# Loading the first group of x through two queues, with new instruction orders

## The edit

SP loads the first half of x's first group (64 partitions) and ACT the second half, as the first instruction of its queue. Both count on the same semaphore, for which DVE waits as before. ACT issues the first fold's weights and the columns behind that load. The turns of all four computing engines are replaced; of the tensor ones the first differences are shown, and the others change in the same manner.

```diff
-            def samples(g, dst, src, signal, swapped=False):
-                for r, o in pairs_of(g, src, swapped):
+            def samples(g, dst, src, signal, swapped=False, halves=slice(0, 2)):
+                for r, o in pairs_of(g, src, swapped)[halves]:
                     sp.dma_start(dst[r, g * PAIRS:(g + 1) * PAIRS, :], o).then_inc(signal, 16)
...
-            samples(0, x_n, x, ld_x[0])
+            samples(0, x_n, x, ld_x[0], halves=slice(0, 1))
...
+            act.dma_start(x_n[D0:P, 0:PAIRS, :], x[0:G].rearrange("(p b) l c -> b l p c", b=2)[1]).then_inc(ld_x[0], 16)
             act.dma_start(fold_w[:, 0:N_QK], wts_d[:, 0:N_QK]).then_inc(ld_qk, 16)
             act.dma_start(cols[:], cols_d).then_inc(ld_cols, 16)
...
     tensor=(
-        (0, 1), (6, 2), (0, 2), (1, 2), (6, 1), (1, 1), (0, 1), (1, 1), (6, 1), (2, 2), (1, 1), (2, 2), (1, 3), (2, 2), (1, 2), (3, 2), (2, 2),
+        (0, 1), (6, 2), (0, 2), (1, 1), (0, 1), (1, 2), (6, 1), (1, 1), (6, 1), (2, 2), (1, 1), (2, 2), (1, 3), (2, 2), (1, 1), (2, 1), (3, 2),
...
     scalar=(
-        (0, 1), (1, 1), (2, 3), (0, 1), (2, 2), (3, 2), (2, 3), (3, 1), (1, 3), (3, 2), (2, 3), (3, 1), (2, 2), (3, 1), (4, 1), (2, 1), (3, 2),
+        (0, 1), (1, 1), (0, 1), (2, 6), (3, 2), (2, 2), (1, 1), (3, 1), (1, 2), (3, 2), (2, 1), (3, 1), (2, 3), (3, 1), (2, 1), (3, 1), (2, 1),
...
```

More of the change, by code:

```diff
@@ L108 @@
     tensor=(
[12 rows of a table removed]
[12 rows of a table added]
     ),
     scalar=(
[8 rows of a table removed]
[8 rows of a table added]
     ),
     gpsimd=(
-        (0, 1), (1, 7), (0, 1), (1, 29), (2, 1), (1, 2), (2, 2), (1, 4), (2, 2), (1, 1), (2, 1), (1, 21), (2, 1), (3, 7), (2, 6), (3, 1), (2, 2),
-        (3, 1), (2, 4), (3, 5), (2, 1), (3, 2), (2, 1), (3, 6),
+        (0, 1), (1, 8), (0, 1), (1, 28), (2, 1), (1, 4), (2, 3), (1, 2), (2, 1), (1, 1), (2, 1), (1, 21), (2, 1), (3, 7), (2, 6), (3, 1), (2, 2),
+        (3, 2), (2, 4), (3, 4), (2, 2), (3, 8),
     ),
     vector=(
[12 rows of a table removed]
[12 rows of a table added]
     ),
```

## What the kernel has to compute

```python
# layer 0: norm over a whole sample, 8 heads of cross attention, key length 64 wide
mu = mean(input, axis=(1, 2)); var = var(input, axis=(1, 2))
xn = (input - mu) * rsqrt(var + EPS) * gamma + beta
q = Wq @ xn + bq ; k, v = Wkv @ context + bkv
att = softmax((q * scale) @ (k * scale)) ; out = Wo @ (att @ v) + bo ; x = input + out
# layer 1: RWKV block (token shift, decay, a scan over 64 steps, group norm, gated feed-forward)
# layer 2: self attention, cross attention (16 heads of 16, masked), MLP of 1024 with gelu
# layer 3: one-head attention over the context, added with the weight alpha
```

## Where the time went without the edit

| | |
|---|---|
| median of 3 runs | 350.29 us (350.09 to 350.52) |
| profiled execution | 351.08 us, span of its slowest core (core 3) 349.3 us |
| spans of the 8 cores | 344.3 to 349.3 us |
| PE busy | 304.7 us, 87% of the span |
| DVE, ACT, POOL busy | 218.4, 179.6, 123.0 us |
| chain that ended last | PE 66%, DVE 16%, ACT 7%, issue 6%, DMA 2% |

### One profiled run, no edit

How to read it: one execution, slowest core, us unless ns; L and a number is a source line. 1 busy time by engine, 2 the same in 40 slices (tenths; PEclk the granted TensorE clock), 3 DMA queues, 4 the chain that set the end, 5 groups by cost and what they waited for, 6 DMA issues and landing times.

```text
span 349.3 us, 6455 instructions; the slowest of 8 cores (344.3 to 349.3 us)
## 1 busy us (share of the span) xinstructions
PE 304.7 (87%) x2430; PEld 223.1 (64%) x2430; DVE 218.4 (63%) x489; ACT 179.6 (51%) x488; POOL 123.0 (35%) x128
## 2 busy tenths in 40 slices
PE   2698999999799999999986999976798679797893
PEld 2575676676447777755554678835576557586781
DVE  1456655643756368989765559998758975484103
ACT  2059788877567566636932344426134444363342
POOL 6035644554353734242430430051027711450200
PEclk9999999999999999999998999996999989999998
DMA  8998920000000000000000000000000000000001
GB/s 174 280 286 221 339 65 3 1 2 0 2 0 2 2 2 0 2 0 3 0 3 0 0 2 0 2 2 0 3 0 2 3 0 2 2 0 2 0 0 63
DMA packets 6511, 12.82 MB, mean 37 GB/s; under 512 B 3408, under 2 KB 5584, under 8 KB 5968
## 3 DMA queue, kind: packets, MB, share of 16 engines
q1 hardware_dynamic: 6192, 11.96, 12.2%
q10 hardware_dynamic: 288, 0.44, 0.5%
HBM read 11.87 MB, written 0.52 MB: 35 GB/s over the span
## 4 chain that ended last, share of the span: by engine, by line
PE 66%; DVE 16%; ACT 7%; issue 6%; DMA 2%; SPq 1%; POOL 1%; DVEq 0%; ACTq 0%; POOLq 0%
PE psum L476 10%; PE psum L499 9%; PE psum L517 8%; PE psum L534 6%; PE psum L540 5%; PE psum L788 4%; PE psum L795 3%; PE psum L642 3%; ACT p L883 3%; DVE av L1350 2%; PE psum L470 2%; PE psum L482 2%; DMA fold_w<-in_wts_dram 2%; PE psum L757 2%; PE psum L528 1%
## 5 line engine op out<-in xcount | busy, mean ns | idle before, releaser
L1086 POOL TENSOR_TENSOR p<-p,rs 128x512 f32<-128x512 f32 x64 | 66.5, 1059 | 89.3 <-DVE rs L1250 89.3
L883 ACT ACTIVATE p<-psum,nm 128x256 f32<-128x256 f32 x128 | 59.2, 478 | 21.2 <-DVE nm L1242 16.3
L1242 DVE TENSOR_REDUCE nm<-psum 128x2 f32<-128x512 f32 x64 | 41.7, 679 | 27.8 <-PE psum L476 27.5
L499 PE MATMUL psum<-wts,p 128*128 128x128 f32 x256 | 39.0, 285 | 2.1 <-ACT pt L840 2.1
L499 PEld LDWEIGHTS psum<-wts,p 128*128 128x128 f32 x256 | 28.7, 144 | 16.9 <-issue 12.5
L476 PE MATMUL psum<-c_n,q 64*128 64x256 f32 x128 | 38.1, 424 | 1.2 <-ACT q L865 0.9
L476 PE MATMUL psum<-c_w,q 64*128 64x256 f32 x128 | 37.9, 423 | 0.6 <-ACT p L883 0.5
L840 ACT ACTIVATE pt<-psum 128x512 f32<-128x512 f32 x48 | 28.1, 602 | 19.3 <-PE psum L499 19.2
L517 PE MATMUL psum<-pt,v 128*64 128x256 f32 x256 | 31.6, 386 | 0.0
L476 PEld LDWEIGHTS psum<-c_n,q 64*128 64x128 f32 x128 | 23.2, 199 | 6.3 <-ACT q L865 2.2
L883 ACT ACTIVATION_READ_ACCUMULATOR p<-psum,nm 128x1 f32 x128 | 26.8, 210 | 0.0
(11 more groups left out here) (202 smaller groups left out, 604.9 us busy)
## 6 DMA issues: line engine op xcount, KB each, us to landing
wts<-in_wts_dram SPq DMA_DIRECT2D x1, 3072.0 KB, 19.0
wts<-in_wts_dram SPq DMA_DIRECT2D x1, 2240.0 KB, 16.4
wts<-in_wts_dram SPq DMA_DIRECT2D x1, 1664.0 KB, 8.6
wts<-in_wts_dram SPq DMA_DIRECT2D x1, 1536.0 KB, 10.4
x_n<-in_x_dram SPq DMA_DIRECT2D x4, 128.0 KB, 5.2
c_n<-in_ctx_dram SPq DMA_DIRECT2D x4, 128.0 KB, 4.7
c_w<-in_ctx_dram SPq DMA_DIRECT2D x4, 128.0 KB, 4.9
out_dram<-xh SPq DMA_DIRECT2D x2, 256.0 KB, 2.2
```

Of the source, the lines that this page charges most:

```text
L499: last = tr(turn_bank(i)[:, kt * C + qt * P:kt * C + (qt + 1) * P], p0[:, i % 4, qt, kt * P:(kt + 1) * P], ident)
L883: last = A(p0[:, i % 4, qt, :], use_banks(u)[e][:, qt * C:(qt + 1) * C], ACT.Exp, bias=nm0[:, i % 8, qt:qt + 1], accum_out=rs0[:, i % 8, q ...
L1086: GT(p, p, rs0[:, i % 8].unsqueeze(2).to_broadcast([P, 2, C]), ALU.mult).then_inc(l0_div, 1)
L1242: V.tensor_reduce(nm0[:, i % 8, :], two(use_banks(u)[e]), AX, ALU.max, negate=True).then_inc(l0_max, 1)
```

## Forecast, written ahead of the run

The prediction took SP's load queue to bound the first 25 us, with TensorE busy nearly without a break after. Gains of 0.61 + 0.85 = 1.46 us at most, less about 0.4, gave 349.2 us, range 348.0 to 350.6.

## Timing with the edit

The edit cost 1.2% of the run time.

| | before | after |
|---|---|---|
| median of 4 runs | 350.19 us (349.94 to 350.52) | 354.98 us (353.37 to 364.86) |
| ratio to before | | 1.0121, 95% interval 1.0086 to 1.0155 |
| profiled execution | 351.08 us | 353.37 us |
| spans of the 8 cores | 344.3 to 349.3 us | 348.2 to 351.5 us |

The kernel became slower by 1.2%, which is 4.2 us (3.0 to 5.4).

The account below looks back on a forecast made before the run.

Parts of the forecast that it names:

- The loads: Start of kernel, SP's queue: one issue fewer brings later loads, the second fold's weights and L470 0.61 us sooner.
- The sum: First 25 us: 0.61 for the issue saved on SP plus 0.85 for TensorE's wait, 1.46 us at most.
- the slower outcome: Weights land no sooner, scores begin 0.75 us later, later stages lose as much: near 351.5 us; slower by over 0.2%: 0.13.
- The filled wait: TensorE behind L470: the second fold's matmuls (L434) fill the wait for ACT's copy of q, worth up to 0.85 us.
- The rest of the orders: All other reorderings of the engines' turns: priced at zero, with a scatter of about a microsecond.

## Review

### Why the prediction was wrong

I had forecast 349.2 us, and it took 354.98. These were the steps.

**The loads.** The claim was that one issue fewer on SP's queue makes the second fold's weights (those of the value and output) land 0.6 us sooner, so that the first projection (L470) starts 0.6 us sooner, and that the norm of x, done 1.3 us before L470, has the slack for it. The issue did come 0.69 us sooner (4.71 against 5.40), but the weights landed 0.8 us later (12.44 against 11.65, means of 8 cores). The sum had also left ACT's queue out; only the sentence on the slower outcome spoke of it. x's half stands at the head of ACT's queue now, and the first fold's weights behind it land at 8.13 instead of 4.93. TensorE waits for them ahead of the norm's means, so x, which lands 1.9 us sooner, gains nothing, and its norm is done at 14.77 instead of 12.39 on the slowest cores: the slack is gone, and L470 starts at 14.92 instead of 13.71, waiting for the norm. With the new loads alone the kernel took 351.32 us, 1.3 us (0.5 to 2.0) more than before. The Trainium skill says in DMA: Bandwidth & Descriptors, section "Rules for kernel authors", not to bother with two transfers to disjoint halves of the partitions, as they share the same DMA engines, whether one engine issues them or two. The trace agrees as far as nothing was won in all: x's two halves landed 1.9 us sooner, and the first fold's 384 KB of weights, issued 0.8 us later, landed 3.2 us later.

**The filled wait.** The claim was that the second fold's matmuls (L434) behind L470 fill TensorE's 0.85 us wait for q, "since TensorE is busy nearly without a break from there on". The wait was filled: TensorE is 0.9 us ahead at 16 us with the new orders alone. But it isn't without a break from there on. With only the early part of the new orders (up to about 62 us) and before's loads, the next scores wait 1.6 us for ACT's exponentials, a wait that wasn't there. That kernel took 350.31 us against 350.36, so 0.85 us of the sum were worth 0.0 (less than 0.5 at best).

**The rest of the orders, the main cause.** The claim was "the other reorderings I price at zero, with a scatter of about a microsecond". This is the step that decided the outcome. With before's loads and before's orders up to 62 us, and only the later part of the orders new, the kernel took 353.08 us against 350.36, 2.7 us (2.0 to 3.5) more. The three parts, loads, early and later orders, sum to 1.3 + 0.0 + 2.7 = 4.0 us, and the whole change cost 4.2 (3.0 to 5.4). With the change's orders and ACT's first two loads swapped, which cured the late weights and put TensorE 1.3 us ahead at 62 us, the kernel still took 352.71 us, 2.6 us more than before.

Where the later part loses is seen in the traces; no run took these places one by one, nor the lists of the four engines. All that follows is in means of the eight cores, in the four kernels that have the new later part (the change, the new orders alone, the change with ACT's loads swapped, the later part alone), against before. Two waits of 0.4 us are new: one of the scores L476 for ACT's exponentials near 145 us, one of L703 for DVE near 175 us. Between 62.7 and 116.8 us 0.5 us are lost, 0.2 of them idle and 0.3 busy. The busy part may be smaller pieces: TensorE changes from one kind of matmul to another 49 times there instead of 46, and on before's chain four of L499 take 0.59 us and eight 1.02, so a piece cut in two costs about 0.16 us more (an estimate from these two figures). Three such cuts would come to 0.5 us, more than the 0.3 found, so this is argued and not shown. A further 0.25 us comes near 230 us, and 0.3 to 0.8 us in the last 10 us. 0.1 to 0.5 us are won back between 175 and 225 us, and 0.2 to 0.3 between 254 and 302 us.

Between 238 and 254 us these kernels lose 0.6 to 1.0 us with no more idle time, and there the loss goes with TensorE's clock, core by core. Before, seven cores took 15.4 to 15.9 us for this stretch and core 3 took 16.8; with the later part alone all eight took 16.6 to 17.0. After, cores 3 and 7 took 15.4 and 15.6 us and the other six 16.6 to 17.0. The granted clock from 236 to 250 us was 0.88 on cores 3 and 7 and 0.76 on those six. Whether the order brings the lower clock isn't shown: before read 0.76 to 0.78 on four cores, and the kernel with the swapped loads and only the early part on six.

The loss of the last 10 us can be read line by line. DVE's timeline in before, core 3, at the end:

```profile
344.12 0.88 DVE L1470 SCALAR_TENSOR_TENSOR xh<-psum,rc,xr 128x256 f32<-128x256 f32 x2 [0.26 <-DVE rc L1465]
...
345.10 0.23 DVE L1465 TENSOR_SCALAR rc<-rc,cols 128x2 f32<-128x2 f32 x1
345.80 0.87 DVE L1470 SCALAR_TENSOR_TENSOR xh<-psum,rc,xr 128x256 f32<-128x256 f32 x2 [0.47 <-PE psum L821]
```

and after, core 7:

```profile
344.96 0.29 DVE L1462 TENSOR_REDUCE nm<-psum 128x2 f32<-128x128 f32 x1 [2.13 <-PE psum L810]
346.02 0.17 DVE L1465 RECIPROCAL rc<-sm 128x2 f32<-128x2 f32 x1 [0.77 <-ACT p L1033]
346.22 0.23 DVE L1466 TENSOR_SCALAR rc<-rc,cols 128x2 f32<-128x2 f32 x1
346.49 0.17 DVE L1465 RECIPROCAL rc<-sm 128x2 f32<-128x2 f32 x1
346.70 0.23 DVE L1466 TENSOR_SCALAR rc<-rc,cols 128x2 f32<-128x2 f32 x1
346.97 1.66 DVE L1471 SCALAR_TENSOR_TENSOR xh<-psum,rc,xr 128x256 f32<-128x256 f32 x4
```

Before, one group's last step (x2, 0.88 us) runs in DVE's wait for the other group's softmax, and its output can leave while the other is finished. After, DVE waits idle for 0.77 us with that step behind the wait, and then does both groups in one piece of 1.66 us. From DVE's maximum (nm) to the last result it takes 3.67 us (344.96 to 348.63) instead of 3.43 (343.24 to 346.67), and both outputs are then stored together. The 0.2 us stand on every core of the kernels with the change's orders (0.4 with the later part alone); the rest of the last 10 us lies behind the last result, where the end of the span follows after 2.76 to 3.07 us instead of 2.66 (means of 8 cores). The turns say the same: before's vector list ends with (6, 2), (7, 2) and the new one with (7, 3), (6, 2), (7, 1).

The prediction's slower outcome, at 351.5 us, named both things that happened: ACT's first weights late behind x, and a loss in later stages. But it gave the late weights no price. Its first 0.75 us came from the second fold's matmuls ahead of the scores, and the early orders, which hold that step, cost 0.0. Its loss in later stages was set as high as that, at 0.75 us, where 2.7 were measured, and no step of it led there.

### What to carry to other kernels

A load that is put at the head of a second queue moves everything behind it: look up who waits for what that queue carried, and what stands behind that wait in program order. An order list that is exchanged as a whole can't be priced by its first ten entries; a local gain at the start was worth nothing on the slowest core here, and the rest of the lists cost 2.7 us. Cutting both lists at a point where they have done the same steps, and joining the halves crosswise, separates such a change with two runs.

### What the runs showed of the hardware

A 64x256 matmul of the scores (L476) took 0.63 us up to 24.0 us in before, core 3, and 0.38 us from 27.1 us on, and the starts of two of them were 0.42 us apart, then 0.21:

```profile
20.19 0.63 PE L476 MATMUL psum<-c_w,q 64*128 64x256 f32 x1
...
20.61 0.63 PE L476 MATMUL psum<-c_w,q 64*128 64x256 f32 x1
...
27.11 0.38 PE L476 MATMUL psum<-c_w,q 64*128 64x256 f32 x1
...
27.32 0.38 PE L476 MATMUL psum<-c_w,q 64*128 64x256 f32 x1
```

The profile prints a granted clock of 1.00 (2.4 GHz) for both stretches, but the 1.00 of the first is no reading: the trace's clock records begin at 26.60 us on this core. Half the spacing from the first record on fits a rise from the lower level (1.2 GHz); no record shows that level before it. With the wait for q filled by other matmuls (the early part of the new orders, core 2), the records begin at 17.56 us, and so do the short matmuls:

```profile
17.13 0.65 PE L475 MATMUL psum<-c_n,q 64*128 64x256 f32 x1
...
17.62 0.38 PE L475 MATMUL psum<-c_n,q 64*128 64x256 f32 x1
...
21.19 0.48 PE L475 MATMUL psum<-c_n,q 64*128 64x256 f32 x1 [1.59 <-ACT p L882]
```

In the mean of the eight cores the records begin at 18.2 us in that kernel and at 24.2 us in before. Up to the same point near 28 us TensorE was busy for 2.2 us less than in before and idle for 1.8 us more: it waited longer for ACT, DVE and POOL. I had not expected a filled wait to bring the short matmuls 6 us forward, nor so little to come of that.

The same program scattered by half a microsecond and more in its first 15 us: the kernel with before's loads and before's orders up to 62 us was 0.5 us later than before at 22 us, through weights that landed at 12.20 instead of 11.65.
